# The first pair's x in two transfers, key-query weights by halves, fewer warm-up products, orders and banks laid out anew

## The edit

- x of pair 0 comes in two transfers of one graph each, the second graph first, each with its own semaphore.
- The epsilon is added to the variances of pair 0 by VectorE (`do_eps0`), not by GpSimd (`do_mom0`).
- The product of key and query weights is issued in four parts, one for each half `m` and each contraction half `c`; ScalarE takes the upper part and VectorE the lower part one half at a time. The first of the four stands ahead of the first turn.
- The 13 warm-up products at the start are 10, and three single ones after the weight products are gone.
- The first `keyq` product takes the two contraction halves one after the other.
- The order of steps on all engines and the PSUM banks are laid out anew, to the end of the kernel. Stores of pair 1 go ahead of those of pair 0.

The diff, cut to its core (the reordering goes on in the same way through the middle layers):

```diff
-WARM_BANK = 3
+WARM_BANK = 0
 KQW_BANK = 5
-SMALL0_BANK = 4
-VBIAS_BANK = 7
-TURN0_BANK = (2, 0, 4, 0)
+SMALL0_BANK = 0
+VBIAS_BANK = 2
+TURN0_BANK = (7, 5, 7, 5)
...
+            def do_load_first(j):
+                last = sync.dma_start(x[:, 0, j], x_in[0, :, j])
+                last.then_inc(s_load_first[j], 16)
...
-            do_load_x(0)
+            do_load_first(1)
+            do_load_first(0)
             do_load_setup(0)
             do_load_setup(1)
             do_load_x(1)
...
             pool.wait_ge(s_aggr0, 2)
-            do_mom0(0)
             do_negmean0(0)
-            pool.wait_ge(s_mom0, 1)
+            pool.wait_ge(s_pool_constants, 4)
+            pool.wait_ge(s_eps0, 1)
             do_rstd0(0)
...
-            def do_upper_kq():
-                last = act.activation(w_hi[:, :, KQ:KB + 1], kqw, ACT.Copy)
+            def do_upper_kq(m):
+                last = act.activation(w_hi[:, m, KQ:KB + 1], kqw[:, m], ACT.Copy)
...
+            act.wait_ge(s_key_query_weights, 3)
+            do_upper_kq(0)
+            act.wait_ge(s_key_query_weights, 4)
+            do_upper_kq(1)
             act.wait_ge(s_turn0, 2)
             do_hi0(0)
-            act.wait_ge(s_key_query_weights, 2)
-            do_upper_kq()
             act.wait_ge(s_load_w0, 16)
             do_upper_v0()
...
+            act.wait_ge(s_load_w2, 16)
+            do_upper_wh()
             do_kbias(3)
...
             pe.wait_ge(s_constants, 1)
-            do_warm_up(13)
+            do_warm_up(10)
+            pe.wait_ge(s_load_setup[0], 16)
+            do_key_query_weights(0, 0)
             pe.wait_ge(s_norm0_0, 1)
             do_turn0(0, 0)
+            do_key_query_weights(0, 1)
+            pe.wait_ge(s_load_setup[1], 16)
+            do_key_query_weights(1, 0)
+            do_key_query_weights(1, 1)
             pe.wait_ge(s_norm0_1, 1)
             do_turn0(0, 1)
-            pe.wait_ge(s_load_setup[0], 16)
-            do_key_query_weights(0)
-            pe.wait_ge(s_load_setup[1], 16)
-            do_key_query_weights(1)
-            do_warm_up(1)
-            do_warm_up(1)
-            do_warm_up(1)
+            do_key_query_biases()
             do_value_rows()
-            do_key_query_biases()
-            pe.wait_ge(s_weights_lower, 1)
-            do_keyq_hi(0)
+            pe.wait_ge(s_bias_terms, 1)
             do_bias_sums()
+            pe.wait_ge(s_hi0, 1)
             pe.wait_ge(s_weights_lower, 2)
-            do_val0_hi(0, 1)
+            do_keyq_hi(0, 0)
+            do_keyq_hi(0, 1)
+            pe.wait_ge(s_weights_lower, 3)
+            do_val0_hi(0, 0)
+            pe.wait_ge(s_norm0_0, 2)
             do_turn0(1, 0)
...
             do_set_ones()
-            vec.wait_ge(s_load_x[0], 16)
+            vec.wait_ge(s_load_first[1], 16)
             do_stat0(0, 1)
+            vec.wait_ge(s_load_first[0], 16)
             do_stat0(0, 0)
...
+            vec.wait_ge(s_aggr0, 2)
+            do_eps0(0)
...
             vec.wait_ge(s_weights_upper, 1)
-            do_lower_kq()
-            vec.wait_ge(s_small_products, 5)
+            do_lower_kq(0)
+            vec.wait_ge(s_weights_upper, 2)
+            do_lower_kq(1)
+            vec.wait_ge(s_small_products, 3)
             do_value_bias()
+            vec.wait_ge(s_weights_upper, 3)
+            do_lower_v0()
+            vec.wait_ge(s_small_products, 4)
+            do_key_vectors()
             vec.wait_ge(s_rstd0, 2)
             do_norm0_0(1)
-            vec.wait_ge(s_weights_upper, 2)
-            do_lower_v0()
...
```

More of the change, by code:

```diff
@@ L29 @@
 S_WK, S_WQ, S_BQ, S_A1, S_BK, S_BV1, S_A2, S_VB, S_TERMS, S_COLS = 0, 256, 512, 513, 515, 516, 518, 520, 521, 525
-WARM_BANK = 3
+WARM_BANK = 0
 KQW_BANK = 5
-SMALL0_BANK = 4
-VBIAS_BANK = 7
-TURN0_BANK = (2, 0, 4, 0)
[L37 to L53, removed]
+SMALL0_BANK = 0
+VBIAS_BANK = 2
+TURN0_BANK = (7, 5, 7, 5)
+TURN1_BANK = (3, 1, 2, 7)
+TURN2_BANK = (6, 1, 6, 7)
+TURN3_BANK = (5, 0, 4, None)
+KEYQ_BANK = (6, 4, 4, 2)
+SCORE0_BANK = (6, 6, 7, 3)
+SJROW_BANK = (2, 2, 6, 7)
+TRANST_BANK = (0, 4, 6, 7)
+WH1ROW_BANK = (4, 0, 3, 7)
+W3ROW_BANK = (7, 7, 7, None)
+ADJK_BANK = (2, 7, 5, None)
+MIX2_BANK = (4, 0, 0, 0)
+VAL0_BANK = (2, 0, 5, 5)
+MIX0_BANK = (3, 0, 3, 3)
+HOP2_BANK = (0, 3, 2, 4)
+HOP10_BANK = (5, 0, 2, 1)
+WH_BANK = (4, 6, 3, 3)
+VQK_BANK = (5, 2, 0, 4)
 QK_BANK = (None, None, None, 6)
 TURN3F_BANK = (None, None, None, 4)
[L56 to L59, removed]
+ADJKF_BANK = (None, None, None, 3)
+W3ROWF_BANK = (None, None, None, 3)
+SUM3_BANK = (0, 6, 7, None)
+SUM3F_BANK = (None, None, None, 3)
 def accumulate(pe, out, terms, start=False, stop=False, seeded=False):
@@ L188, in graph_layers_kernel @@
         sum3f = by_bank(SUM3F_BANK)
-        s_load_x = [sem(f"load_x_{i}") for i in range(4)]
+        s_load_first = [sem(f"load_first_{i}") for i in range(2)]
+        s_load_x = [None] + [sem(f"load_x_{i}") for i in range(1, 4)]
         s_load_setup = [sem(f"load_setup_{i}") for i in range(2)]
@@ L201, in graph_layers_kernel @@
         s_store = sem("store")
+        s_xb = sem("xb")
+        s_penalty = sem("penalty")
+        s_bias_terms = sem("bias_terms")
+        s_colrstd3 = sem("colrstd3")
         s_pool_constants = sem("pool_constants")
@@ L446, in do_xb @@
                 last = pool.tensor_tensor(x[:, p], x[:, p], value_bias[:, 0:1, :].broadcast_to([P, G, D]), ALU.add)
+                last.then_inc(s_xb, 1)
             def do_att0(p):
@@ L577, in _ @@
             do_att0(2)
+            pool.wait_ge(s_aggr1, 4)
+            do_negmean1(1)
+            do_mom1(1)
             pool.wait_ge(s_mom1, 2)
@@ L933, in _ @@
             act.wait_ge(s_hop2_lo, 6)
-            do_hop2_up(2)
             do_hop2_cols(2)
[L936 to L939, removed]
+            do_upper_attention2()
             act.wait_ge(s_hop1_t, 4)
             do_hop1_up(1)
+            do_hop2_up(2)
+            act.wait_ge(s_sjrow, 6)
+            do_leaky1(2, 0)
+            do_leaky1(2, 1)
+            act.wait_ge(s_hop2_lo, 8)
+            do_hop2_cols(3)
+            do_hop2_up(3)
+            act.wait_ge(s_leaky1, 6)
+            do_exp1(2)
+            act.wait_ge(s_x2, 4)
+            do_negtotal2(1)
+            act.wait_ge(s_norm2p, 2)
+            do_square2(0, 1)
             act.wait_ge(s_turn2, 2)
             do_hi2(0)
[L944 to L953, removed]
+            act.wait_ge(s_norm2p, 3)
+            do_square2(1, 1)
+            do_square2(0, 0)
+            do_leaky1(3, 0)
+            act.wait_ge(s_turn2, 4)
+            do_hi2(1)
+            do_square2(1, 0)
             act.wait_ge(s_sjrow, 8)
@@ L972, in _ @@
             do_leaky2(0, 0)
-            do_wh_out(0, 1)
-            act.wait_ge(s_turn2, 4)
-            do_hi2(1)
-            act.wait_ge(s_masked2, 2)
-            do_exp2(0, 0)
-            do_exp2(0, 1)
+            act.wait_ge(s_rstd2, 2)
+            act.wait_ge(s_wh_lo, 3)
+            do_wh_cols(1, 1)
             act.wait_ge(s_hop1_t, 6)
             do_hop1_up(2)
-            act.wait_ge(s_rstd2, 2)
-            act.wait_ge(s_wh_lo, 3)
             do_wh_out(1, 1)
-            do_wh_cols(1, 1)
             act.wait_ge(s_wh_lo, 4)
             do_wh_cols(1, 0)
-            do_wh_out(1, 0)
+            act.wait_ge(s_masked2, 1)
+            do_exp2(0, 0)
+            act.wait_ge(s_masked2, 2)
+            do_exp2(0, 1)
+            do_wh_out(0, 1)
+            act.wait_ge(s_wh1row, 4)
+            do_leaky2(1, 1)
+            do_leaky2(1, 0)
             act.wait_ge(s_x2, 6)
@@ L1074, in _ @@
             do_negtotal3(2)
-            act.wait_ge(s_rstd3, 2)
-            act.wait_ge(s_vqk_lo, 3)
+            act.wait_ge(s_mix2, 7)
+            do_elu_exp(3, 0)
+            act.wait_ge(s_mix2, 8)
+            do_elu_exp(3, 1)
             do_qk_out(1, 1)
@@ L1138, in do_warm_up, with do_key_query_weights @@
                 last.then_inc(s_small_products, 1)
-            def do_key_query_weights(c):
-                for m in range(C):
-                    last = pe.matmul(kqw[:, m], w_setup[:, c, S_WK + P * m:S_WK + P * (m + 1)],
-                                     w_setup[:, c, S_WQ:S_WQ + D + 1], start=(c == 0), stop=(c == C - 1))
+            def do_key_query_weights(c, m):
+                last = pe.matmul(kqw[:, m], w_setup[:, c, S_WK + P * m:S_WK + P * (m + 1)],
+                                 w_setup[:, c, S_WQ:S_WQ + D + 1], start=(c == 0), stop=(c == C - 1))
                 last.then_inc(s_key_query_weights, 1)
@@ L1165, in do_turn0, with do_keyq_hi @@
                 last.then_inc(s_turn0, 1)
-            def do_keyq_hi(p):
+            def do_keyq_hi(p, c):
                 for m in range(C):
-                    last = accumulate(pe, keyq(p)[:, m], [(w[:, :, P * m:P * (m + 1)], h_hi[:, p]) for w in w_kq], start=(m == 0))
+                    for w in w_kq:
+                        last = pe.matmul(keyq(p)[:, m], w[:, c, P * m:P * (m + 1)], h_hi[:, p, c],
```

(169 more changed lines are left out.)

771 lines of the change are left out of this document (339 added, 432 removed).

## The program it belongs to

```python
h = maximum(layernorm(x), 0)
# layer 0
query, key, value = h @ Wq.T + bq, h @ Wk.T + bk, h @ Wv.T + bv
w = adj * exp(query @ key.T);  w = w / sum(w, axis=2)
x = x + w @ value
# layer 1, with h = maximum(layernorm(x), 0)
Xw = h @ Wv1 + bv1;  e = leaky_relu(sj + si + ab)        # sj, si: Xw times two vectors
T = adj * exp(e) / sum(adj * exp(e), axis=-1)
x = x + relu(h @ Wk[0] + T @ h @ Wk[1] + T @ T @ h @ Wk[2] + biases)
# layer 2, with a new h
Wh = h @ W;  e = leaky_relu(Wh1 + Wh2.T)
att = softmax(where(adj > 0.5, e, -9e15), axis=1);  x = x + elu(att @ Wh)
# layer 3, with a new h
q, k = split(h @ W_qk.T);  w = softmax(sum(q @ k.T / 8 * adj, -1), axis=1)
x = x + w * (h @ W_v.T)
```

## The kernel as it stood

| what | value |
|---|---|
| time of the kernel, median of 2 runs | 97.32 us (93.6 and 101.04) |
| time of the profiled execution | 93.62 us |
| its span, slowest core (core 7) | 91.8 us |
| spans of all cores | 90.0 to 91.8 us |
| PE busy | 85.9 us, 94% of the span |
| VectorE (DVE) busy | 64.7 us, 70% |
| ScalarE (ACT) busy | 60.7 us, 66% |
| GpSimd (POOL) busy | 54.7 us, 60% |
| read from HBM, written | 5.14 MB, 1.05 MB |
| PEclk in the 40 slices of the span | 9999995899999999999999999999999999999999 |

### Its profile

How to read it: one execution, slowest core, us unless ns; L and a number is a source line. 1 busy time by engine, 2 the same in 40 slices (tenths; PEclk the granted TensorE clock), 3 DMA queues, 4 the chain that set the end, 5 groups by cost and what they waited for, 6 DMA issues and landing times.

```text
span 91.8 us, 1809 instructions; the slowest of 8 cores (90.0 to 91.8 us)
## 1 busy us (share of the span) xinstructions
PE 85.9 (94%) x586; PEld 79.5 (87%) x586; DVE 64.7 (70%) x247; ACT 60.7 (66%) x191; POOL 54.7 (60%) x100
## 2 busy tenths in 40 slices
PE   5999959999999999999999999999999999899950
PEld 4758959999999997899999988998999989799840
DVE  0144599398997974999968866638569478676790
ACT  5002404789877858229589599659999998989300
POOL 4053398467978999664976370595664663369300
PEclk9999995899999999999999999999999999999999
DMA  2999999961000000000000000000000000000353
GB/s 19 276 227 301 321 289 308 258 214 34 0 0 0 0 4 11 0 0 0 0 0 0 7 0 0 0 0 0 0 4 0 7 0 0 4 0 0 123 199 135
DMA packets 4293, 6.29 MB, mean 69 GB/s; under 512 B 438, under 2 KB 2748, under 8 KB 4284
## 3 DMA queue, kind: packets, MB, share of 16 engines
q1 hardware_dynamic: 4284, 6.19, 23.0%
HBM read 5.14 MB, written 1.05 MB: 67 GB/s over the span
## 4 chain that ended last, share of the span: by engine, by line
PE 66%; POOL 11%; DVE 11%; DMA 4%; ACT 3%; issue 2%; ACTq 0%
PE psum L66 40%; PE psum L1131 6%; DMA x<-x_in 4%; POOL x L446 3%; PE psum L1246 3%; PE psum L1164 2%; POOL att_rest L453 2%; DVE y L1850 2%; PE psum L1231 2%; PE psum L1185 2%; PE psum L1142 2%; DVE w_lo L1702 2%; POOL att L449 2%; POOL rstd L465 1%; PE psum L1196 1%
## 5 line engine op out<-in xcount | busy, mean ns | idle before, releaser
L66 PE MATMUL psum<-w_hi,h_hi 128*128 128x258 f32 (+4 forms) x84 | 27.2, 340 | 1.2 <-DVE w_lo L1702 0.9
L66 PE MATMUL psum<-w_lo,h_hi 128*128 128x258 f32 (+4 forms) x84 | 25.4, 317 | 0.0
L66 PE MATMUL psum<-w_hi,h_lo 128*128 128x258 f32 (+4 forms) x84 | 19.0, 330 | 0.0
L66 PEld LDWEIGHTS psum<-w_hi,h_hi 128*128 128x128 f32 x84 | 16.2, 193 | 1.9 <-DVE w_lo L1702 1.0
L66 PEld LDWEIGHTS psum<-w_lo,h_hi 128*128 128x128 f32 x84 | 16.3, 194 | 0.4
L66 PEld LDWEIGHTS psum<-w_hi,h_lo 128*128 128x128 f32 x84 | 12.7, 194 | 0.2
L1137 PE MATMUL psum<-ones_r 128*128 128x512 f32 x16 | 6.9, 605 | 1.0 <-DVE ones_r L1686 1.0
L679 ACT ACTIVATE h_hi<-psum 128x512 fp32r<-128x512 f32 x4 | 2.4, 599 | 6.8 <-PE psum L1164 6.7
L486 POOL TENSOR_SCALAR normed<-x,negtotal 128x256 f32<-128x256 f32 x8 | 3.8, 480 | 5.0 <-ACT negtotal L744 5.0
L446 POOL TENSOR_TENSOR x<-x,value_bias 128x512 f32<-128x512 f32 x4 | 5.7, 1417 | 1.6 <-DVE value_bias L1725 1.4
L1137 PEld LDWEIGHTS psum<-ones_r 128*128 128x128 f32 x16 | 4.8, 305 | 2.1 <-DVE ones_r L1686 1.0
(11 more groups left out here) (185 smaller groups left out, 274.7 us busy)
## 6 DMA issues: line engine op xcount, KB each, us to landing
x<-x_in SPq DMA_DIRECT2D x4, 256.0 KB, 5.9
y_out<-y SPq DMA_DIRECT2D x8, 128.0 KB, 1.8
w_all<-weights_in SPq DMA_DIRECT2D x1, 770.0 KB, 9.2
w_all<-weights_in SPq DMA_DIRECT2D x1, 642.0 KB, 10.3
w_setup<-setup_in SPq DMA_DIRECT2D x2, 262.5 KB, 3.9
adjT<-adjT_in SPq DMA_DIRECT2D x4, 128.0 KB, 7.8
attention_rows<-attention_in SPq DMA_DIRECT2D x1, 512.0 KB, 6.8
adj<-adj_in SPq DMA_DIRECT2D x4, 128.0 KB, 9.3
```

Of the source, the lines that this page charges most:

```text
L66: last = pe.matmul(out, a, b, start=(start and n == 0), stop=(stop and n == len(steps) - 1), skip_group_check=seeded)
```

## Timing with the edit

New time over old: 1.0163, so slower.

| | before | changed |
|---|---|---|
| median of all runs | 93.49 us (10 runs) | 95.65 us (11 runs) |
| lowest, highest | 92.75, 101.04 us | 94.22, 96.45 us |
| profiled execution, its span | 93.62, 91.8 us | 96.23, 94.4 us |

The changed kernel takes 1.0163 times the time before, with a 95% interval of 1.0093 to 1.0234: it is slower, by some 1.5 us; whether by more than 2% the interval leaves open. Disturbed runs are left out of this ratio, and since the changed kernel's slowest core also varies by itself, the medians of all runs stand in the table (their ratio is 1.023). The forecast was 92.0 us, within 90.3 to 94.2.

What follows compares the result with a forecast made beforehand. TensorE was taken to bound the kernel, busy 69.42 of 70 us from 18 to 88 us. 93.6 - 1.6 (earlier value products) + 0.2 (middle) = 92.2, and possibly regained clock made it 92.0 us, between 90.3 and 94.2.

Steps and rivals of the forecast that it cites:

- the new order there can only lose: Middle, 18 to 88 us: TensorE busy 69.42 of 70 us; VectorE has less lead, so about 0.2 us is lost.
- The value products begin 1.6 us earlier: Start: statistics, GpSimd step, weight products, half-by-half work and value weights split earlier together bring value products 1.6 us forward.
- the old 1.70 us: Start chain: the lower part of the value weights takes 1.70 us, ending at 13.20; TensorE waits 0.9 us for it.
- Splitting the transfer of x gives 0.3 us: Start: first statistics come about 0.3 us earlier, estimated from the split of a 3.51 us transfer.
- The three dropped warm-up products lie in a wait and give nothing: Start: the three dropped there lie in a wait, the later three filled one; they give nothing by themselves.
- The lower clock behind the wait for the value weights costs 1.7 us and stays: From 12 to 18 us: clock averages 0.72, costing 1.7 us; the idle time probably stays, so nothing counted back.
- The way to the other side: Start: idle times at 6 and 11 us, longer lower clock and ScalarE's earlier wait add 2 us, giving 95.0; slower 0.10.

## Afterwards

### Why the prediction was wrong

The forecast was 92.0 us, 1.5 us faster; the kernel became 1.6% slower (ratio 1.0163, 1.0093 to 1.0234). The main cause is the new order of steps, with its PSUM banks, behind the start. With it the stretch from the first value product to the last product of all takes 76.0 to 77.5 us on the eight cores, where it took 73.8 us on six of them before, and that is more than the new start wins (1.9 us at most). With the old order behind the new start, and x of pair 0 in one transfer, the kernel became faster: 0.9794 (0.9707 to 0.9882), the stretch 73.8 to 75.0 us. With the new order and the same single transfer it was at 1.0195 (1.0092 to 1.0299), the stretch 76.6 to 78.4 us. These two kernels differ in the order and the banks and in little else, such as the split of the first `keyq` product.

The second cause is the transfer of x in two parts, behind which the setup weights land late, on some cores by 2 us and more. With two transfers and the new start in front of the old order the kernel took 1.0330 (1.0218 to 1.0441; 1.024 by the medians of all runs). So each cause is enough by itself to undo the gain, and taking out either one alone did not bring it back. Nor do they add up: by the medians of all runs the changed kernel, with both, stands at 1.023, the new start with only the new order at 1.013, and the new start with only the two transfers at 1.024. Why they don't stays open.

Point by point:

- *TensorE bounds the stretch from 18 to 88 us, so the new order there can only lose, and will lose about 0.2 us.* The sign was right, and the size was the step that failed: the term measured 3.0 us. That TensorE was 99% busy said how little slack the old order had, and not how little a new one could lose. Some 1.1 us of it is one collision: GpSimd's split of the layer 3 weights (1.91 us) came to run beside a VectorE masking step, which took 1.93 us for 0.29 and delayed the VectorE step for which TensorE waited. With x in one transfer, one extra wait that keeps the two apart took the ratio from 1.0195 to 0.9974 (0.9928 to 1.0019). The other 1.9 us were not isolated. VectorE has four more long steps between 17 and 25 us (0.96 and 0.53 us for 0.41, 0.78 for 0.28, 0.57 for 0.39, each beside a GpSimd step), but two such steps stood in the kernel before as well (0.86 and 0.55 us for 0.41). TensorE is idle for 0.25 us between 20 and 26 us, where it was never idle before; which of the reordered steps costs what stays open.
- *The value products begin 1.6 us earlier.* Near enough on the best cores, with up to 1.9 us, but by luck, since the terms were others; against 12.86 us on an undisturbed core before, five cores began them 0.6 to 1.9 us earlier, and the three that took longest 1.0 us earlier, 0.1 us later and 0.8 us later. On the earliest core the weight products end only 0.6 us earlier. The largest term is one that the forecast lacked: the split of the value weights took 0.69 us for 1.77, since it no longer begins behind GpSimd's addition of the value bias (10.88 to 12.25 us on core 5 before). The forecast read the old 1.70 us as the step's own duration, and it held the same kind of collision.
- *Splitting the transfer of x gives 0.3 us.* It does bring the first half of x earlier, but the missing step is what it does to the transfers behind it. The setup weights landed 4.5 to 6.0 us after issue for 3.9 to 4.6, and were issued 0.45 us later. In the kernel before, with nothing changed but the split, that cost nothing clear of noise (ratio 1.0024, 0.9979 to 1.0070); there thirteen warm-up products and the turns stand in front. In the new start a weight product follows the tenth warm-up product, and TensorE waited for the transfer by up to 2.4 us. With the new start in front of the old order, the kernel took 1.0330 (1.0218 to 1.0441) with two transfers and 0.9794 with one: 4 to 5% for one transfer more.
- *The three dropped warm-up products lie in a wait and give nothing.* They gave nothing, and their absence probably cost, together with the weight product that follows them at once; the kernel with the new start and two transfers was not tried with thirteen. On two of the eight cores the wait behind the tenth was followed by products 0.43 us apart where 0.22 is usual, for some 3 us. By the Trainium skill, "TensorE: Matmul & The Clock Gate", Wait — 56ns, not 53.3ns?, back-to-back products of 512 columns stand 426.7 ns apart at 1.2 GHz and 215.7 at 2.4. The trace agrees: the warm-up products of 512 columns begin 0.43 us apart and end 0.22 to 0.26 us apart on seven of eight cores before. So those two cores ran their weight products at the lower level; on one of them the granted clock reads 0.50 from 8 to 11 us.
- *The lower clock behind the wait for the value weights costs 1.7 us and stays.* This was read from the slowest core and taken for all. The rows of the other cores show it on two of eight before (cores 4 and 7, 91.2 and 91.8 us; the others 90.0 to 90.5), and on none after. It was worth about 1.3 us of the slowest core's time. It went, against the forecast, and a worse tail came in its place, 93.6 and 94.4 us.

The range of 90.3 to 94.2 us was too narrow on the high side. The way to the other side that the forecast named, 95.0 us by idle times at 6 and 11 us with a longer lower clock, is in part what two cores show; a slower kernel was given a chance of 0.10.

### What to carry to other kernels

Where the time is that of the slowest of eight cores, read a start on all eight: a transfer that lands 1 us late on one core can set the time, and the page of the profile shows one core only. Before VectorE and GpSimd steps are reordered, list which pairs run beside each other and have their inputs in SBUF; a VectorE step of 0.3 us that begins behind a GpSimd step can take as long as that step, and giving GpSimd's step a neighbour that reads PSUM cost nothing here. A stretch in which the bottleneck engine is 99% busy has little gain to offer and much to lose, here 3 us, most of which did not show as idle time. So a new order for it needs a measurement of its own, apart from the change that it comes with. And where a change has several parts, taking out one may show nothing, as here: only with both losing parts out did the gain appear.

### What the runs showed of the hardware that was not expected

- The granted clock has to be read with its first record in mind. A stretch without a record shows as 1.00 in the profile. On core 6 of the changed kernel the first record begins at 10.3 us, and until then its products ran 0.43 us apart, while from 5 to 7 us the clock reads 1.00. The same holds for the warm-up, of which the first products are 0.43 us apart on every core. The distance between equal products is the better gauge there.
- After the warm-up a wait did not by itself lower the pace: with the new start and two transfers, a core with a wait of 2.1 us (core 2) ran its last weight products 0.22 us apart, and one with 1.8 us (core 5) ran all of them 0.43 us apart. On both the warm-up had run 0.43 us apart to its end at 5.7 us. On core 2 the record of the full clock begins at 6.2 us, within the wait, and on core 5 only at 16.7 us. By these records core 5 had not lost the full clock, it had not yet been given it. Core 0 of the changed kernel did lose it: 1.00 from 4.2 us, then 0.50 from 7.6 to 11.0 us, behind an idle time from 5.0 to 7.4 us.
- One transfer of 256 KB cut in two of 128 KB made the next two transfers on the same queue, the setup weights, land later, though the bytes in front of them were the same: 4.4 to 6.3 us after their own issue in the four kernels with two transfers, and 3.8 to 5.1 in the four with one (mean of the two). Between 2 and 5 us a core's DMA engines moved 120 to 200 GB/s in the former and 196 to 267 in the latter. Why was not isolated.
